# Conv inputs in buffers of their own and half products between the two halves of a unit's input in a state-space kernel

## The chip, the cores and the metric

The kernel runs on one core of a Trainium2 chip. The metric is the time of one execution on the device in microseconds, lower is better. TensorE (PE) does the matrix products, VectorE (DVE) the recurrence, ScalarE (ACT) activations and copies, GpSimd (POOL) elementwise products and the issue of accumulating transfers, SyncE (SP) the other transfers.

## The reference

One sequence of 4096 steps of width 256 goes through two Mamba layers, each added to its input, then a layer norm, then a mixture of eight experts and a second layer norm. The change touches the Mamba layers only:

```python
xz = x_normed @ in_w.T ; xb, z = split(xz)            # 256 -> 2 x 512
xb = silu(conv1d(xb, 4 taps, per channel) + conv_b)
delta, Bm, Cm = split(xb @ xp_w.T)                    # 16, 16, 16
delta = softplus(delta @ dt_w.T + dt_b)
dA = exp(delta[..., None] * -exp(a_log))
mi = delta[..., None] * Bm * xb[..., None]
for t in range(L):
    v = 0.6 * v + mi[t]
    h = dA[t] * h + v
    y[t] = sum_n(h * C[t])
out = ((y + D * xb) * silu(z)) @ out_w.T
```

## The kernel before

Each layer's sequence is cut into 16 chunks of 256 steps (`TC`), so 32 chunks are worked through, c = 0 to 31. The 512 channels are four heads of 128 (`ET`), the 256 steps four blocks of 64 (`NB`), so a chunk has 16 **units** u, with head `u // 4` and block `u % 4`. There is no scheduler: every engine has its own loop `main(g, c)` and runs its list in the order in which it stands. PE and DVE and POOL run one thing per unit, and a table `items` with rows (slot, kind, step) says which further steps stand at each unit. The kind says for which chunk: own is c, front c+1, pre c+2, back c-1, late c-2. ACT and SP have plain lists.

At a unit PE multiplies the decaying inputs (`v_unit`, L823): four products on 64 rows each, as two pairs. The two of a pair run side by side on the two halves of the array's rows. The second pair writes the two banks the other way round, so PE waits between the pairs for `v_half_done`. The result `pv` has two buffers; the input of unit u waits until the scan of unit u-2 has ended. DVE then adds the carried state and runs two scans (L998) over it and `da`, the exponentials that ACT wrote. POOL multiplies by C (L1099) and issues three accumulating transfers a head that add 16 states down to 2; `n_sum` (L838) adds the last two to the seed `D * x` which ACT wrote into `pY` (`seed`, L425), and DVE multiplies by `silu(z)` (`gate`).

Between the inputs of the units PE also computes the input side of later chunks. The products go through two PSUM buffers `pp` in a fixed order of jobs; a job needs the read of the job before the last by ACT (`ring`). The chain for one chunk is: `x_transpose`, `xnT_scale` (ACT), `x_part(0)`, `x_part(1)`, `xb_copy` (ACT, L469), four `conv` steps (one a head, each four products with the taps as diagonal weights, L724), `conv_out` (ACT), `xc_silu` (ACT), `x_proj` (L746), `dbc_copy` (ACT), `dt_proj` (L756), `softplus_in` and `softplus_ln` (ACT) with `softplus_sum`, `correction`, `step_size`, `step_input` on DVE, and last the transposes `u_block(0)` to `u_block(3)` with `mid_state`, copied by `ut_copy` and `mid_copy`. `exps(et, n0, n1)` are ACT's exponentials for head et and states n0 to n1; the last part ends with two small copies (L589, L591), for which DVE waits at the end of the head before. They can start when `n_sum(et)` of the chunk before has read `da`.

Two buffers have two tenants. `tmp1` (`t1`) holds the outputs of `conv_out` and then softplus's and `step_input`'s values, which the u blocks transpose. `tmp3` holds the conv inputs `xb` and then softplus's 1 + exp (`t3`).

Of the kernel before, what the change touches and what calls it, by code (L numbers as in the profile page):

```python
# [53 lines left out]
B_ROW, DT_ROW, C_ROW = 32, 64, 80  # L54
# [11 lines left out]
P_DTB = P_CB + ET  # L66
P_DP = P_DTB + ET
# [34 lines left out]
def job_xt(g, k):  # L102

    return JOBS * g - (0 if k == 0 else 2 if k == 1 else 6)


def job_x(g, k, i):

    return JOBS * g + (1 + i if k == 0 else i - 1 if k == 1 else (-5, -2)[i])


def job_conv(g, k, i):

    return JOBS * g + i + (3 if k == 0 else 1)


def job_xp(g):

    return JOBS * g + 5


def job_dt(g, i):

    return JOBS * g + 6 + i


def job_u(g, k, b):

    return JOBS * g + (8 + b if k in (0, GC - 1) else (10, 11, 13, 14)[b])


def job_z(g, c, i):

    return JOBS * g + i + (12 if c == GC - 1 else 17)


def build_mamba(nc, ins, seq):

    with ExitStack() as ctx:
# [21 lines left out]
        xk = sb("xk", [P, TC])  # L161
# [74 lines left out]
        AHEAD = {"own": 0, "front": 1, "pre": 2, "back": -1, "late": -2}  # L236
# [21 lines left out]
        def _(sp):  # L258
# [17 lines left out]
            def load_x(g, c):  # L276
                if c:

                    sp.wait_ge(s["proj_done"], job_xt(g - 1, c - 1) + 1)
                    take_waits(sp, s["waited_sp"])  # L280
                if c <= NC:
                    sp.wait_ge(s["x_copied"], 16)
                if c >= NC:
                    sp.wait_ge(s["xo_stored"], 16 * (g - (NC - 1)))
                    take_waits(sp, s["waited_sp"])
                sp.dma_start(x_in[:], seq[bass.ds(g * TC, TC), :].rearrange(
                    "(j p) d -> p j d", p=P)).then_inc(s["x_loaded"], 16)

            def store_c(g, c):
                q = c % 2  # L290
                sp.wait_ge(s["proj_read"], job_xp(g) + 1)
# [48 lines left out]
            def main(g, c):  # L340
                if c == NC - 2:

                    sp.wait_ge(s["proj_done"], job_x(NC - 1, NC - 1, 1) + 1)
                    load_w_x(1)
                for kind, f in items:
                    d = 3 if kind == "pre2" else AHEAD[kind]
                    if f is load_c and c == NC - 2:

                        sp.wait_ge(s["proj_done"], job_dt(NC - 1, 1) + 1)
                        load_w_xp(1)  # L350
                    if f is load_c and c == NC - 1:

                        sp.wait_ge(s["proj_done"], job_z(NC - 1, NC - 1, 1) + 1)
# [8 lines left out]
            def front(g, c):  # L362
                sp.wait_ge(s["proj_done"], job_xt(0, 0) + 1)
# [15 lines left out]
        def _(act):  # L379
# [28 lines left out]
            def set_next_diag(g, c):  # L408

                if c == NC - 2:  # L410
                    act.wait_ge(s["proj_done"], job_conv(NC - 1, NC - 1, 1) + 1)
                    set_diag(1)

            def seed(et):


                def f(g, c):
# [4 lines left out]
                    if et == ET - 1:  # L422
                        act.wait_ge(s["xk_done"], g + 1)
                    of = xk[:] if et == ET - 1 else xc[c % 2][:, et, :]
# [4 lines left out]
            def square(g, c):  # L429
                act.wait_ge(s["x_loaded"], 16 * (g + 1))  # L430
                for j in range(TJ):
                    i = act.activation(xnT[c % 2][:, j, :], x_in[:, j, :], ACT.Square,
                                       accum_out=ssq[:, j:j + 1])
                i.then_inc(s["sq_done"], 1)

            def x_norm(g, c):
                act.wait_ge(s["sq_done"], g + 1)
# [9 lines left out]
            def halo_front(g, c):  # L447
                if c:
                    act.wait_ge(s["dl_done"], g)
# [4 lines left out]
            def xnT_scale(g, c):  # L454
                q, j = c % 2, job_xt(g, c)
                slot = job_xt(0, c) % 2
                if c >= 2:
                    act.wait_ge(s["proj_done"], job_z(g - 2, c - 2, 1) + 1)
# [6 lines left out]
            def xb_copy(i):  # L465
                def f(g, c):
                    slot = job_x(0, c, i) % 2
                    act.wait_ge(s["proj_done"], job_x(g, c, i) + 1)
# [4 lines left out]
            def z_silu(i):  # L473
                def f(g, c):
                    q, slot = c % 2, job_z(0, c, i) % 2
                    if i == 0 and c >= 2:
                        act.wait_ge(s["gate_done"], ET * (g - 1))
                    act.wait_ge(s["proj_done"], job_z(g, c, i) + 1)
# [4 lines left out]
            def halo_keep(g, c):  # L483
                act.wait_ge(s["proj_read"], job_x(g, c, 1) + 1)
# [3 lines left out]
            def conv_out(i):  # L488
                def f(g, c):
                    slot = job_conv(0, c, i) % 2  # L490
                    act.wait_ge(s["proj_done"], job_conv(g, c, i) + 1)
                    for e in range(2):
                        et = 2 * i + e
                        o = act.activation(t1[:, et, :], pp[slot][:, e, :], ACT.Identity,  # L494
# [4 lines left out]
            def xc_silu(g, c):  # L499
                q = c % 2  # L500
                act.wait_ge(s["proj_read"], job_conv(g, c, 1) + 1)
                if c >= 2:
                    act.wait_ge(s["seeded"], ET * (g - 1) - 1)
                    act.wait_ge(s["xk_done"], g - 1)
                act.activation(xc[q][:], t1, ACT.Silu).then_inc(s["xc_done"], 1)

            def keep_xc(g, c):
                if c:
                    act.wait_ge(s["seeded"], ET * g)
                act.activation(xk[:], xc[c % 2][:, ET - 1, :], ACT.Copy).then_inc(s["xk_done"], 1)  # L510
# [4 lines left out]
            def dbc_copy(g, c):  # L515
                act.wait_ge(s["proj_done"], job_xp(g) + 1)
                if c:
                    act.wait_ge(s["c_stored"], 16 * g)
                act.activation(dbc[:, :, TIME_ROW:KU], flat[job_xp(0) % 2][0:DBC, 0:TC].rearrange(
                    "p (b t) -> p b t", b=NB), ACT.Copy).then_inc(s["proj_read"], 1)  # L520

            def softplus_in(g, c):
# [24 lines left out]
            def ut_copy(b):  # L547


                def f(g, c):  # L550
                    q, j = c % 2, job_u(0, c, b)
                    if b == 0 and c >= 2:
                        act.wait_ge(s["v_done"], NU * (g - 1))
                    act.wait_ge(s["proj_done"], job_u(g, c, b) + 1)
# [11 lines left out]
            def mid_copy(g, c):  # L566

                q, j = c % 2, job_u(0, c, NB - 1)
# [26 lines left out]
            def front(g, c):  # L595
# [17 lines left out]
                for f in (xnT_scale, halo_front, xb_copy(0), xb_copy(1), halo_keep, conv_out(0)):  # L613
                    f(1, 1)

            items = [("front", conv_out(1)),
                     ("own", exps(1, 0, N)),
                     ("own", z_silu(0)),
                     ("own", z_silu(1)),
                     ("back", seed(2)),  # L620
                     ("back", keep_xc),
                     ("front", xc_silu),
                     ("pre", square),
                     ("own", exp_ln),
                     ("front", dbc_copy),
                     ("pre", x_norm),
                     ("own", exps(2, 0, 8)),
                     ("front", softplus_in),
                     ("back", seed(3)),
                     ("own", exps(2, 8, 12)),  # L630
                     ("front", softplus_ln),
                     ("own", exps(2, 12, N)),
                     ("pre", xnT_scale),
                     ("own", exps(3, 0, 8)),
                     ("own", seed(0)),
                     ("own", set_next_diag),
# [1100 lines left out]
```

## Time and profile before

| | us |
|---|---|
| median of three runs | 2723.3 (2721.6 to 2725.2) |
| the profiled execution | 2718.5 |
| its span, first to last instruction | 2716.7 |
| PE busy in the span | 2268.7 (84%) |
| DVE, POOL, ACT busy | 1915.5, 1913.9, 1796.5 |
| span from 0 to 124, 124 to 2200, 2200 to the end | 124, 2076, 517 |

The first stretch is the front of the first chunk and chunk 0, the middle the repeated chunks, and the last the drain of the scan and the experts, which the change leaves alone. In the views that follow, times count from the start of the span. A row of the timeline merges neighbouring instructions of one line. A product in this precision is recorded as two (x8 is four products). The square brackets hold how long the engine was idle ahead of the row and on whom it waited. A row's start less the start before gives the time that a piece takes in the queue, which is less than its duration where neighbours overlap.

### The profile page before, as it was taken

Reading aid. Unit: us, or ns where it says so; the run is one execution under the profiler, and the core shown is the slowest. Engines: PE = TensorE matmul, PEld = TensorE weight load, DVE = VectorE, ACT = ScalarE, POOL = GpSimd, SP = SyncE. Lnnn points to the kernel's source line nnn. Section 1 sums busy time; section 2 is a strip of 40 time slices with the busy share of each in tenths; the row PEclk is TensorE's granted clock in tenths of the full one; section 3 lists DMA queues with packets and bytes.
Section 4 is the critical chain, followed back from the end, with each engine's and each line's share of the span. In section 5 each row is a group of like instructions: output and inputs, shape, how many; then the busy total and the mean of one; then the engine's idle time right before and its main releaser. Section 6 shows DMA issues by size and latency. Waiting matters only on the chain. (4 is left out here: it accounts for less than half of the span.)

```text
span 2716.7 us, 35616 instructions
## 1 busy us (share of the span) xinstructions
PE 2268.7 (84%) x10344; PEld 1306.0 (48%) x10344; DVE 1915.5 (71%) x3026; ACT 1796.5 (66%) x4082; POOL 1913.9 (70%) x1039
## 2 busy tenths in 40 slices
PE   6888888888888888888888888888888874439994
PEld 3444444444444444544444444444444433426662
DVE  1777777787777778777777777777777783562222
ACT  5777777777777778777777777777777752202223
POOL 0677777777777777777777777777777781017773
PEclk7889999999999999999999999999999886559997
DMA  4588888888888888888888888888888898304556
GB/s 136 85 145 150 148 152 147 150 148 151 150 150 150 150 149 163 154 148 159 152 152 151 150 150 150 150 150 150 150 150 150 148 164 221 124 16 94 103 102 153
DMA packets 294127, 388.05 MB, mean 143 GB/s; under 512 B 16800, under 2 KB 206496, under 8 KB 293984
## 3 DMA queue, kind: packets, MB, share of 16 engines
q0 software_dynamic: 215120, 255.89, 61.7%
q1 hardware_dynamic: 77344, 130.65, 14.4%
q8 instruction: 39, 0.64, 0.1%
q10 hardware_dynamic: 1584, 0.54, 0.1%
q14 instruction: 40, 0.33, 0.0%
HBM read 122.26 MB, written 34.08 MB: 58 GB/s over the span
## 5 line engine op out<-in xcount | busy, mean ns | idle before, releaser
L1099 POOL TENSOR_TENSOR da<-da,cb 128x1024 f32<-128x1024 f32 x512 | 1387.8, 2710 | 430.1 <-DVE hlast L1011 228.6
L998 DVE TENSOR_TENSOR_SCAN da<-da,pv 128x512 f32<-128x512 f32 x1024 | 1193.9, 1208 | 17.7
L823 PE MATMUL pv<-mv,ut 64*128 64x256 f32 x4096 | 754.0, 450 | 206.2 <-DVE da L998 171.8
L584 ACT ACTIVATE da<-dl,rate 128x256 f32<-128x256 f32 x2048 | 850.0, 496 | 18.1 <-PE pY L838 10.5
L823 PEld LDWEIGHTS pv<-mv,ut 64*128 64x128 f32 x4096 | 329.0, 195 | 613.7 <-DVE da L998 265.2
L992 DVE TENSOR_TENSOR pv<-pv,first 128x16 f32<-128x16 f32 x512 | 91.5, 179 | 360.9 <-PE pv L823 353.1
L694 PE MATMUL pp<-xnT,w_in 128*128 128x256 f32 x1024 | 287.2, 429 | 1.9 <-ACT xnT L461 1.9
L694 PEld LDWEIGHTS pp<-xnT,w_in 128*128 128x128 f32 x1024 | 208.1, 214 | 81.8 <-issue 50.6
L724 PE MATMUL pp<-tmp,wdiag 128*128 128x256 f32 x1024 | 245.9, 388 | 0.0
L724 PEld LDWEIGHTS pp<-tmp,wdiag 128*128 128x128 f32 x1024 | 186.7, 189 | 82.9 <-issue 60.6
L1107 POOL DMA_DIRECT2D da<-da x128 | 166.2, 1299 | 83.4 <-POOL da L1099 82.3
L1130 POOL DMA_DIRECT2D da<-da x128 | 212.3, 1659 | 5.1 <-DMA da<-da 4.7
L1646 POOL DMA_INDIRECT x2s<-x_table,token x64 | 62.0, 969 | 207.3 <-DVE gate L1594 187.4
L838 PE MATMUL pY<-da,ident 128*128 128x256 f32 x512 | 146.2, 410 | 55.8 <-DMA da<-da 30.1
L1118 POOL DMA_DIRECT2D da<-da x128 | 165.2, 1291 | 7.7 <-DMA da<-da 7.7
L559 ACT ACTIVATE ut<-pp 96x512 f32<-96x512 f32 x126 | 74.5, 591 | 128.7 <-PE pp L794 126.0
L838 PEld LDWEIGHTS pY<-da,ident 128*128 128x128 f32 x512 | 91.8, 195 | 115.7 <-issue 96.7
L1323 ACT ACTIVATE xeT<-pX 128x512 f32<-128x512 f32 x32 | 17.6, 595 | 194.4 <-PE pX L1410 194.4
L791 PE MATMUL pp<-ut,mv 128*16 128x512 f32 x252 | 134.3, 615 | 6.5 <-ACT ut L557 2.1
L1657 POOL DMA_INDIRECT x_total<-x2s,token x64 | 120.0, 1875 | 27.5 <-issue 18.9
L469 ACT ACTIVATE tmp<-pp 128x512 f32<-128x512 f32 x64 | 38.2, 597 | 142.0 <-PE pp L694 142.0
L494 ACT ACTIVATE tmp<-pp,prm 128x256 f32<-128x256 f32 x128 | 53.6, 470 | 115.9 <-PE pp L724 115.1
(163 smaller groups left out, 2835.0 us busy)
## 6 DMA issues: line engine op xcount, KB each, us to landing
da<-da POOLq DMA_DIRECT2D x128, 1024.0 KB, 8.3
cb<-c_rows SPq DMA_DIRECT2D x128, 512.0 KB, 5.8
da<-da POOLq DMA_DIRECT2D x128, 512.0 KB, 5.9
da<-da POOLq DMA_DIRECT2D x128, 256.0 KB, 6.9
xo<-seq SPq DMA_DIRECT2D x32, 256.0 KB, 4.4
seq<-xo SPq DMA_DIRECT2D x32, 256.0 KB, 2.2
w<-in_w SPq DMA_DIRECT2D x16, 512.0 KB, 5.4
x_in<-seq SPq DMA_DIRECT2D x31, 256.0 KB, 2.8
```

The source lines that it names most:

```text
L584: ins_ = act.activation(da[et][:, :, n, :], dl[q][:, et, :].rearrange("p (b t) -> p b t", b=NB), ACT.Exp, scale=rate[c // NC][:, et, n:n + 1])
L694: mm = pe.matmul(pp[slot][:, e, :], w_in[:, k, m:m + P], xnT[q][:, k, :], start=(k == 0), stop=(k == DK - 1))
L724: mm = pe.matmul(pp[slot][:, e, :], wdiag[:, et, k, :], xb[:, et, k:k + TC], start=(k == 0), stop=(k == TAPS - 1))
L791: mm = pe.matmul(flat[slot][0:N, :], mv[from_q][from_b][:, :, HT], ut[from_q][from_b][:], start=True, stop=True)
L823: return pe.matmul(pv[u % 2][:, to, k * HT:(k + 1) * HT], ut[q][b][rows, et * P:(et + 1) * P], mv[q][b][rows, to, 0:HT], start=True, stop= ...
L838: mm = pe.matmul(pY[:, 0:TC], ident[:], da[et][:, :, n, :], start=False, stop=(n == LEFT - 1), skip_group_check=True)
L998: dve.tensor_tensor_scan(a[:, to], a[:, to], v[:, to], 0.0, ALU.mult, ALU.add).then_inc(s["scan_done"], 1)
L1099: pool.tensor_tensor(h, h, cb[:, b, :], ALU.mult).then_inc(s["p_done"], 1)
L1107: pool.dma_start(to[:, :, 0:N // 2, :], to[:, :, N // 2:N, :], accum_op=ALU.add).then_inc(s["halves_added"], 16)
L1118: pool.dma_start(da[et][:, :, 0:N // 4, :], da[et][:, :, N // 4:N // 2, :], accum_op=ALU.add).then_inc(s["quarters_added"], 16)
L1130: pool.dma_start(da[et][:, :, 0:N // 8, :], da[et][:, :, N // 8:N // 4, :], accum_op=ALU.add).then_inc(s["eighths_added"], 16)
L1657: pool.indirect_dma_start(total, bass.IndirectOffsetOnAxis(ap=token[:, e, g:g + 1], axis=0), oe[q][:, g, :], None, compute_op=ALU.add).the ...
```

## The change

- `xb`, `t3` and the outputs of `conv_out` (`cv`) get buffers of their own, and `square` writes to `squares` and not into `xnT`. So `halo_front` no longer waits for `step_size`, and conv work of chunk c+2 may stand ahead of softplus work of chunk c+1. `xk` keeps two heads and is written by `keep_xc` in the chunk itself.
- All jobs of the input side are reordered: z, x_proj, dt, x_transpose, x, conv, u. The conv steps of chunk c+2 move from units 14 to 0 to units 7 to 10, x_part from 10 and 13 to 6 and 7, x_transpose from 7 to 5, x_proj from 4 to 3, dt_proj from 5 to 4, z_part from 2 and 3 to 0 and 1, out_proj from 5 and 6 to 2.
- `v_unit` becomes `v_first` and `v_second`. In nine units a half step (two products) stands between them (table `amid`), and its other half behind them. Steps are cut in halves for this. No product is added or taken away.
- The bias of dt becomes a row of the dt weights, against a row of ones that `dbc_copy` adds. `softplus_in` then reads both heads of a buffer at once: four operations of 512 columns in place of eight of 256.
- ACT's list follows: z_silu and xc_silu first, exps(1) in two parts around dbc_copy, xb_copy and halo_keep ahead of exps(3), conv_out inside and behind it, and square and x_norm at the end, one chunk further ahead. seed(2) stands behind exps(1).
- DVE's softplus steps move one unit forward, to 6, 7 and 8, and the residual from 7 to 4. POOL's and SP's lists keep their order; load_x waits for x_transpose and store_xo for the residual, which now stand earlier.

```diff
-        tmp3 = sb("tmp3", [P, ET * (TC + TAPS - 1)])
-        xb = tmp3[:, :].rearrange("p (e t) -> p e t", e=ET)
-        t3 = tmp3[:, 0:ET * TC].rearrange("p (e t) -> p e t", e=ET)
+        xb = sb("xb", [P, ET, TC + TAPS - 1])
+        t3_ = sb("t3", [P, ET, TC])
+        t3 = t3_[:]
+        cv = sb("cv", [P, ET, TC])
...
             def halo_front(g, c):
                 if c:
-                    act.wait_ge(s["dl_done"], g)
+                    act.wait_ge(s["proj_done"], job("conv", g - 1, c - 1, 1) + 1)
...
                 for i in range(2):
-                    for e in range(2):
-                        et = 2 * i + e
-                        bias = prm[c // NC][:, P_DTB + et:P_DTB + et + 1]
-                        act.activation(t1[:, et, :], pp[j % 2][:, e, :], ACT.Abs, bias=bias)
-                        last = act.activation(dl[q][:, et, :], pp[j % 2][:, e, :], ACT.Relu, bias=bias)
-                    last.then_inc(s["proj_read"], 1)
+                    act.activation(t1[:, 2 * i:2 * i + 2, :], pp[j % 2][:], ACT.Abs)
+                    act.activation(dl[q][:, 2 * i:2 * i + 2, :], pp[j % 2][:], ACT.Relu).then_inc(s["proj_read"], 1)
...
-                part(0, 0)
-                part(1, 1).then_inc(s["v_half_done"], 1)
+                v_part(g, c, u, 0, 0)
+                v_part(g, c, u, 1, 1).then_inc(s["v_half_done"], 1)
+
+            def v_second(g, c, u):
                 pe.wait_ge(s["v_half_done"], NU * g + u + 1)
-                part(0, 1)
-                part(1, 0).then_inc(s["v_done"], 1)
+                v_part(g, c, u, 0, 1)
+                v_part(g, c, u, 1, 0).then_inc(s["v_done"], 1)
...
+            amid = [(0, "own", z_part(0, 0)),
...
+                    (6, "pre", x_part(0, 0)),
...
             def main(g, c):
-                table = slots(items, g, c)
+                table, halfway = slots(items, g, c), slots(amid, g, c)
                 for u in range(NU):
-                    v_unit(g, c, u)
+                    v_first(g, c, u)
+                    for f in halfway.get(u, []):
+                        f()
+                    v_second(g, c, u)
```

PE, units 6 to 8 of chunk 1, before (L823 is a unit's input, L694 x_part, L838 n_sum, L769 b_transpose, L686 x_transpose):

```order
L823 MATMUL pv0<-mv12,ut12 128x8x32 x4
L823 MATMUL pv1<-mv13,ut13 128x8x32 x4
L686 MATMUL pp0<-ident,x_in 128x128 x4
L823 MATMUL pv0<-mv10,ut10 128x8x32 x4
L838 MATMUL pY<-da3,ident 128x256 x2
L823 MATMUL pv1<-mv11,ut11 128x8x32 x4
L769 MATMUL pD<-ident,dbc 128x96 x4
```

The same units in the changed kernel (L813 is a unit's input, L687 x_part, L718 conv, L841 n_sum):

```order
L813 MATMUL pv0<-mv12,ut12 128x8x32 x2
L687 MATMUL pp1<-xnT1,w_in 128x256 x2
L813 MATMUL pv0<-mv12,ut12 128x8x32 x2
L687 MATMUL pp1<-xnT1,w_in 128x256 x2
L813 MATMUL pv1<-mv13,ut13 128x8x32 x2
L687 MATMUL pp0<-xnT1,w_in 128x256 x2
L813 MATMUL pv1<-mv13,ut13 128x8x32 x2
L687 MATMUL pp0<-xnT1,w_in 128x256 x2
L718 MATMUL pp1<-xb,wdiag 128x256 x4
L813 MATMUL pv0<-mv10,ut10 128x8x32 x2
L718 MATMUL pp1<-xb,wdiag 128x256 x2
```

x_part and the first conv now stand in these units, and halves of them stand inside the inputs.

ACT from dbc_copy of chunk 2 on, before (L519 dbc_copy, L534 and L535 softplus_in, L425 a seed, L545 softplus_ln):

```order
L519 ACTIVATE dbc<-pp1 96x4x64
L438 ACTIVATE ln_ssq<-ssq,eps_col 128x2
L441 ACTIVATE rstd<-ln_ssq 128x2
L444 ACTIVATE x_in<-x_in,rstd 128x256 x2
L584 ACTIVATE da2<-dl1,rate0 128x4x64 x8
L534 ACTIVATE tmp1<-pp0,prm0 128x256
L535 ACTIVATE dl0<-pp0,prm0 128x256
```

and in the changed kernel (L513 dbc_copy, L414 a seed, L526 and L527 softplus_in, L529 and L533 its exp and one-plus, L453 xnT_scale):

```order
L513 ACTIVATE dbc<-pp1,prm0 96x4x64
L577 ACTIVATE da1<-dl1,rate0 128x4x64 x6
L582 ACTIVATE a01<-da1 128x64
L584 ACTIVATE da1<-zcol 128x64
L414 ACTIVATE pY<-xk,prm0 128x256
L526 ACTIVATE tmp1<-pp0 128x512
L527 ACTIVATE dl0<-pp0 128x512
L526 ACTIVATE tmp1<-pp1 128x512
L527 ACTIVATE dl0<-pp1 128x512
L529 ACTIVATE tmp1<-tmp1 128x1024
L533 ACTIVATE t3<-tmp1,one_col 128x1024
L453 ACTIVATE xnT1<-pp0,prm0 128x256 x2
```

Six exponentials of head 1 and the seed now stand between dbc_copy and softplus_in, where eight of head 2 and x_norm stood.

Further down ACT's list, the conv inputs (before, L452 halo_front, L469 xb_copy; the seed is seed(0)):

```order
L461 ACTIVATE xnT1<-pp0,prm0 128x256 x2
L584 ACTIVATE da3<-dl1,rate0 128x4x64 x8
L425 ACTIVATE pY<-xc1,prm0 128x256
L452 ACTIVATE tmp3<-halo 128x4x3
L469 ACTIVATE tmp3<-pp1 128x2x256
L584 ACTIVATE da3<-dl1,rate0 128x4x64 x8
```

and changed (L538 softplus_ln, L444 halo_front, L461 xb_copy; the seed is seed(3)):

```order
L453 ACTIVATE xnT1<-pp0,prm0 128x256 x2
L577 ACTIVATE da2<-dl1,rate0 128x4x64 x8
L538 ACTIVATE tmp1<-t3 128x1024
L414 ACTIVATE pY<-xk,prm0 128x256
L577 ACTIVATE da2<-dl1,rate0 128x4x64 x8
L582 ACTIVATE a02<-da2 128x64
L584 ACTIVATE da2<-zcol 128x64
L444 ACTIVATE xb<-halo 128x4x3
L461 ACTIVATE xb<-pp1 128x2x256
L461 ACTIVATE xb<-pp0 128x2x256
```

Both copies of the conv inputs stand behind all of head 2's exponentials and softplus_ln; one of them stood amid head 3's.

## Rows read from the trace of the kernel before

**Rows 1.** The page's busy times: us, share of the span, instructions, by engine.

```profile
PE 2268.7 (84%) x10344; PEld 1306.0 (48%) x10344; DVE 1915.5 (71%) x3026; ACT 1796.5 (66%) x4082; POOL 1913.9 (70%) x1039
```

**Rows 2.** Windows: busy us by engine, then granted clock, DMA share, GB/s; one chunk.

```profile
755.33:823.60 68.27, 60.55 (x282) 33.49 (x281) 54.30 (x81) 52.27 (x120) 54.03 (x29) 0.95 0.85 150
```

**Rows 3.** Timeline of PE, same stretch: start, us, line, shapes, count, idle before.

```profile
769.70 1.13 PE L838 MATMUL pY<-da,ident 128*128 128x256 f32 x4 [0.85 <-ACT pY L425]
771.10 1.97 PE L746 MATMUL pp<-xc,w_xp 128*96 128x256 f32 x8 [0.27 <-ACT xc L505]
...
787.72 1.47 PE L823 MATMUL pv<-mv,ut 64*128 64x256 f32 x8 [2.48 <-DVE da L998]
...
792.63 2.52 PE L823 MATMUL pv<-mv,ut 64*128 64x256 f32 x8 [2.96 <-DVE da L998]
795.07 2.91 PE L694 MATMUL pp<-xnT,w_in 128*128 128x256 f32 x8
797.91 1.47 PE L823 MATMUL pv<-mv,ut 64*128 64x256 f32 x8
...
826.83 1.03 PE L838 MATMUL pY<-da,ident 128*128 128x256 f32 x4
827.79 2.67 PE L823 MATMUL pv<-mv,ut 64*128 64x256 f32 x16
```

**Rows 4.** Timeline of PE's weight loads: inputs of units 1 to 3.

```profile
760.29 0.73 PEld L823 LDWEIGHTS pv<-mv,ut 64*128 64x128 f32 x8 [0.47 <-PE pv L823]
761.49 0.30 PEld L823 LDWEIGHTS pv<-mv,ut 64*128 64x128 f32 x4 [0.47 <-PE pv L823]
762.12 1.59 PEld L694 LDWEIGHTS pp<-xnT,w_in 128*128 128x128 f32 x8 [0.33 <-issue]
764.04 0.30 PEld L823 LDWEIGHTS pv<-mv,ut 64*128 64x128 f32 x4 [0.33 <-issue]
```

**Rows 5.** Timeline of DVE: softplus_sum, unit 7's add, the wait for head 2's copies.

```profile
782.20 3.01 DVE L929 TENSOR_TENSOR dl<-dl,tmp 128x1024 f32<-128x1024 f32 x1
785.13 0.17 DVE L992 TENSOR_TENSOR pv<-pv,first 128x16 f32<-128x16 f32 x1
...
788.69 0.18 DVE L980 TENSOR_TENSOR first<-a,hlast 128x16 f32<-128x16 f32 x1 [1.03 <-ACT da L591]
```

**Rows 6.** Timeline of ACT: dbc_copy to xb_copy, and the layer's diagonals.

```profile
773.18 0.38 ACT L519 ACTIVATE dbc<-pp 96x256 f32<-96x256 f32 x1
...
774.83 3.29 ACT L584 ACTIVATE da<-dl,rate 128x256 f32<-128x256 f32 x8
778.03 0.45 ACT L534 ACTIVATE tmp<-pp,prm 128x256 f32<-128x256 f32 x1
...
781.02 1.06 ACT L538 ACTIVATE tmp<-tmp 128x1024 f32<-128x1024 f32 x1
782.11 1.15 ACT L540 ACTIVATE tmp<-tmp,one_col 128x1024 f32<-128x1024 f32 x1
783.17 0.46 ACT L425 ACTIVATE pY<-xk,prm 128x256 f32<-128x256 f32 x1
...
785.24 1.06 ACT L545 ACTIVATE tmp<-tmp 128x1024 f32<-128x1024 f32 x1
786.20 1.69 ACT L584 ACTIVATE da<-dl,rate 128x256 f32<-128x256 f32 x4
...
788.42 0.82 ACT L461 ACTIVATE xnT<-pp,prm 128x256 f32<-128x256 f32 x2
...
798.02 0.60 ACT L469 ACTIVATE tmp<-pp 128x512 f32<-128x512 f32 x1 [3.11 <-PE pp L694]
...
1068.53 4.77 ACT L398 ACTIVATE wdiag<-ident,prm 128x128 f32<-128x128 f32 x16
```

**Rows 7.** Windows of 2 us: the granted clock is the third number from the end.

```profile
720.00:722.00 2.00, 1.45 (x12) 0.67 (x8) 1.51 (x5) 1.97 (x7) 1.18 (x1) 0.97 1.04 183
1042.00:1044.00 2.00, 0.00 (x0) 0.00 (x0) 1.97 (x6) 1.89 (x4) 1.14 (x3) 1.00 0.35 43
```

More of the change, by code:

```diff
@@ L53 @@
 DBC = 96
-B_ROW, DT_ROW, C_ROW = 32, 64, 80
+B_ROW, C_ROW, DT_ROW = 32, 48, 64
 PAD = 32
@@ L234, in chunks @@
             return run
-        AHEAD = {"own": 0, "front": 1, "pre": 2, "back": -1, "late": -2}
+        AHEAD = {"own": 0, "front": 1, "pre": 2, "far": 3, "back": -1, "late": -2}
         def there(kind, c):
@@ L612, in front @@
                 mid_copy(0, 0)
-                for f in (xnT_scale, halo_front, xb_copy(0), xb_copy(1), halo_keep, conv_out(0)):
+                for f in (xnT_scale, halo_front, xb_copy(0), xb_copy(1), halo_keep, conv_out(0), conv_out(1)):
                     f(1, 1)
-            items = [("front", conv_out(1)),
-                     ("own", exps(1, 0, N)),
-                     ("own", z_silu(0)),
+                square(2, 2)
+                x_norm(2, 2)
+            items = [("own", z_silu(0)),
                      ("own", z_silu(1)),
-                     ("back", seed(2)),
[L621 to L626, printed above, removed]
+                     ("front", xc_silu),
+                     ("own", exp_ln),
+                     ("own", exps(1, 0, 10)),
+                     ("front", dbc_copy),
+                     ("own", exps(1, 10, N)),
+                     ("back", seed(2)),
+                     ("own", set_next_diag),
+                     ("front", softplus_in),
+                     ("pre", xnT_scale),
                      ("own", exps(2, 0, 8)),
-                     ("front", softplus_in),
+                     ("front", softplus_ln),
                      ("back", seed(3)),
[L630 to L636, printed above, removed]
+                     ("own", exps(2, 8, N)),
                      ("pre", halo_front),
                      ("pre", xb_copy(0)),
-                     ("own", exps(3, 8, N)),
+                     ("pre", xb_copy(1)),
+                     ("pre", halo_keep),
+                     ("own", keep_xc),
+                     ("own", exps(3, 0, 4)),
+                     ("pre", conv_out(0)),
+                     ("own", seed(0)),
+                     ("own", exps(3, 4, N)),
+                     ("pre", conv_out(1)),
                      ("front", ut_copy(0)),
@@ L642, in _ @@
                      ("front", exps(0, 0, 4)),
-                     ("pre", xb_copy(1)),
-                     ("pre", halo_keep),
                      ("front", ut_copy(2)),
-                     ("front", exps(0, 4, 10)),
+                     ("own", seed(1)),
+                     ("front", exps(0, 4, 8)),
                      ("front", ut_copy(3)),
-                     ("own", seed(1)),
-                     ("front", exps(0, 10, 13)),
+                     ("front", exps(0, 8, 12)),
                      ("front", mid_copy),
-                     ("front", exps(0, 13, N)),
-                     ("pre", conv_out(0))]
+                     ("front", exps(0, 12, N)),
+                     ("far", square),
+                     ("far", x_norm)]
             def main(g, c):
@@ L740, in x_proj @@
[L740 to L748 removed]
+                    slot = at("z", c, i) % 2
@@ L855, in f, with whole @@
                             pe.wait_ge(s["w_out_loaded"], 16)
-                    for e in range(ET):
+                    for e in range(2 * part, 2 * part + 2):
                         mm = pe.matmul(pD[:, j * D:(j + 1) * D], y[q][:, e, j * P:(j + 1) * P],
                                        w_out[:, e, :], start=(e == 0), stop=(e == ET - 1))
-                    if j == TJ - 1:
+                    if j == TJ - 1 and part == 1:
                         mm.then_inc(s["out_done"], 1)
                 return f
+            def whole(f, *which):
+                return [f(*which, part) for part in range(2)]
             def front(g, c):
-                for f in (x_transpose, x_part(0), x_part(1), conv(0), conv(1), conv(2), conv(3), x_proj, dt_proj,
-                          b_transpose):
+                project_and_conv = [f for i in range(2) for f in whole(x_part, i)]
+                project_and_conv += [f for et in range(ET) for f in whole(conv, et)]
+                for f in [x_transpose] + project_and_conv + whole(x_proj) + [dt_proj, b_transpose]:
                     f(g, c)
```

319 lines of the change are left out of this document (174 added, 145 removed).

## The prediction

> **What bounds the kernel now.** I read the page's busy shares first: TensorE (PE) 84%, the other three 66 to 71% [rows 1]. That is an average over two programs in a row, so the next view is one repeated chunk. In the timeline the first product of a chunk stands 68.27 us after the one before, in chunk after chunk, and in such a chunk PE is busy 60.5 us, VectorE (DVE) 54.3, ScalarE (ACT) 52.3, GpSimd 54.0, with a granted clock of 0.95 and a DMA share of 0.85 [rows 2]. Nothing is full. So the third view is what PE waits for [rows 3]: 0.85 and 0.27 us in unit 4 for ACT, then 2.48 and 2.96 us ahead of the inputs of units 9 and 10 for DVE's scan. Ahead of the second one the granted clock falls to 0.5, and the input of unit 10 and the projection behind it take 2.44 and 2.84 us from start to start, where they take 1.40 and 1.92 at full clock [rows 4]. So the low clock costs 1.04 + 0.92 = 2.0 us on the path. Elsewhere (units 13 to 0) it is DVE that waits, because PE has two or three projections queued ahead of a unit's input. PE's own work at full clock is 68.27 - 6.56 (the four waits) - 2.0 = 59.7 us a chunk.
>
> **The new order, step by step.** I follow one repeated chunk, with t = 0 where PE starts the input of unit 0. All prices are starts of one row to starts of the next.
>
> *The split input.* A unit's input is two pairs of products. Between 760.29 and 761.49 lie a second pair with another unit behind it and that unit's first pair, 1.20 us: 0.43 and 0.77. With full-height work behind it the second pair takes 0.63 [rows 4]. So the wait inside a unit costs 0.34 us. A projection (four products) adds 1.92 [rows 4], a two-product group 0.96 (n_sum, 826.83 to 827.79 [rows 3]) and about 0.1 more ahead of an input. In the new order a split unit is 0.63 + 1.06 + 0.63, its other half 1.06: 3.38 against 1.40 + 1.92 = 3.32. The half product fills the inner wait, but the array changes twice more between half-height and full-height weights, 0.2 us each time. Bounds for a split: -0.34 (the changes are free) to +0.1 us. I take +0.06, since the half has n_sum's very shape. Nine units are split: PE's own work goes from 59.7 to about 60.3.
>
> The weight load is where this shows: it sits idle 0.33 us ahead of each group that follows a unit's input [rows 4]. [...] No run here shows a split yet.
>
> *PE, units 0 to 3.* Work after the inputs is even: units take 4.3, 3.4, 5.2 and 3.4 us, and x_proj of the next chunk is complete at t = 16.2. Nothing waits: ACT comes from square and x_norm, now at the end of its loop, and z_silu and xc_silu end at 9.3, where x_proj wants xc at 13.6.
>
> *ACT from 16.2.* ACT has done ten exponentials of head 1 by 14.6 and stands at dbc_copy. From there on every step waits for the one before it, and the sum runs over two engines [rows 6, 3]: dbc_copy 0.38; exponentials 10 to 15 and the two small copies 3.03 (2.22 for four, 0.40 for each more); seed(2) 0.46. This seed now stands behind exps(1), and n_sum(2) needs it, so PE waits in unit 4 from 17.8 to 20.1 with dt_proj and the input of unit 5 queued behind. n_sum(2) 0.96, dt_proj to its third product 0.85. Then softplus_in: eight operations took 778.03 to 781.02, 2.99 us; now four of 512 columns, each 0.5 to 0.6 as xb_copy's (798.02), 2.1. That is the one clear saving, 0.9 us, from the bias as a row of ones. Exp 1.09, one-plus 1.06, xnT_scale 0.71 (ends at 27.0; x_part(0,0) in unit 6 waits for it, 2.2 us), eight exponentials 3.20, ln 0.96, seed(3) 0.46, eight exponentials with copies 3.84, halo_front 0.20, xb_copy(0) 0.60. Sum 19.9: xb_copy(0) ends at 36.1. The ln needs DVE's softplus_sum, now in unit 6. DVE waits for the copies of head 1 until 19.8, then residual, units 4 and 5 at 2.53 + 0.2 each, gate(2) and the 2.93 of the sum [rows 5]: it ends at 29.6, and ACT is there at 30.2. This is late by nothing, with 0.6 us in hand.
>
> *PE, unit 7.* conv(0) now stands here and needs xb_copy(0). PE's work from unit 4 on is 3.4 + 2.0 + 3.4 + 3.4 = 12.2 us. It reaches conv(0) at 33.1, and waits 3.0 us more. So between x_proj and conv(0) PE does 12.2 us of work in 19.9. In the kernel before, conv stood in units 14 to 0, and xb_copy(0) in ACT's exps(3) had a whole unit of cover; that cover is gone.
>
> *The rest of the chunk.* From conv(0) to the next x_proj PE has 60.3 - 12.2 = 48.1 us. I went through the waits: scans end 1.4 us or more before the input that needs their buffer; exps(3) waits for n_sum(3) in unit 8 (42.2) and is complete at 50.7, needed at 55; the u copies end 0.2 to 1.2 us before the u blocks want them, the last one (mid_state) being the tightest; exps(0) of the next chunk is 1.6 us late for DVE, and DVE has made that up by unit 1. eighths land well ahead of their n_sum, as GpSimd's list has not moved. SP's load_x is released in unit 5 and not 7, and store_xo after unit 4's residual and not 7's; both have half a chunk of cover.
>
> **The sum.** 19.9 + 48.1 = 68.0 us a chunk at full clock. PE now idles in three stretches, 2.3, 2.2 and 3.0 us, 7.5 in all where it was 6.6, with 5 to 6 us of work between. What idle time does to the clock the windows show [rows 7]: 1042 to 1044, with no work at all, stayed at 1.00, one of 2.48 us was followed by the fall at the end of 720 to 722. The third new one is longer than either. I take one low stretch a chunk on the path at the price of today's, 2.0 us; bounds none and two (4.0). That gives 70.0 us, 1.8 more than 68.27. There are 32 chunks, the first and last differ, so I count 30: 54 us. The sixteen copies for the second layer's diagonals (4.77 us [rows 6]) move onto ACT's path once, ahead of softplus_in; they count 3. The profiled execution is 2718.5 us with a span of 2716.7; the median of the runs is 4.8 above it. The forecast on the median is 2723.3 + 57 = **2780 us**. What follows the chunks is untouched.
>
> **The rivals.**
> *The clock holds* (chance 0.20). The same 68.0 us, and no low stretch on the path: the three idle stretches are apart, where today's two are 2.2 us apart. 2723.3 - 0.27 x 30 + 3 = 2718 us, 18 either way from 0.6 us of error a chunk: faster 0.08, same 0.06, slower 0.06.
> *The split pays* (0.14). The changes of weights hide under the running pairs and each split gives back 0.34; seven of the nine lie between conv(0) and x_proj, 0.4 x 7 = 2.8 us below my sum. With one low stretch 67.2 a chunk, 2694 us; with none 65.2, 2634. For it: 0.47 us in which the load waits for the pair in each unit. Against it: the 0.33 before each group.
> *The spread is worth what it looks* (0.08). ACT is ahead after all, and a chunk is PE's 60.3 plus 2 of waits: 62.3, which is 2547 us. Against it: the 19.9 above is bare durations, and DMA, 0.85 of 68.27 = 58 us, would be 0.93 full.
> *Two low stretches* (0.16). The low clock also meets n_sum(2) and dt_proj, which now sit in ACT's path, and again conv(0). 68.0 + 4.0 = 72.0, 3.7 x 30: 2835 us.
> That the change does not do what it says, that is, that the half product covers no waiting, is no case by itself: it is 0.06 a split in my own sum.
> The forecast has 0.42, its own range 2745 to 2815.
>
> **How the numbers follow.** A measurement of this kernel tells about 0.2% (5.4 us) from no change. Faster: 0.08 + 0.14 + 0.08 = 0.30. Same: 0.06. Slower: 0.06 + 0.42 + 0.16 = 0.64. Range: 2665 to 2835 leaves out the spread at its full worth, half of the split's case and the upper half of the two low stretches, 0.2 in all.
>
> **What would show it.** In a repeated chunk of the changed kernel: n_sum(2) waits about 2.3 us for ACT's seed; x_part(0,0) in unit 6 waits about 2 us for xnT_scale; conv(0) in unit 7 waits about 3 us for xb_copy; DVE hardly waits in units 12 to 15; PE's busy time is about 60, its clock 0.5 somewhere in units 7 to 9. The step fails if conv(0) does not wait, if a split unit with its halves takes 3.0 and not 3.4, or if the clock stays at 1.00. A wait ahead of mid_state or in the u blocks would add to the sum, since nothing covers it.

## The result and the profile after

The changed kernel takes 2777.7 us (median of 4, 2774.9 to 2785.0) where the kernel before takes 2722.4: a ratio of 1.0208, 95% interval 1.0185 to 1.0231. It is 55 us slower; the forecast was 57 more. The profiled execution has a span of 2782.9 us and is the slowest of the four, 7 us above the median.

The page's busy times and the windows of one chunk and of the repeated stretch, for the changed kernel. They answer to [rows 1, 2]:

```profile
PE 2403.8 (86%) x10344; PEld 1326.9 (48%) x10344; DVE 1899.4 (68%) x3026; ACT 1772.1 (64%) x3962; POOL 1979.1 (71%) x1039
```

```profile
750.21:820.53 70.32, 65.46 (x281) 34.37 (x280) 53.65 (x82) 51.49 (x117) 55.98 (x29) 0.90 0.83 147
...
130.00:2200.00 2070.00, 1903.68 (x8191) 1000.30 (x8188) 1568.30 (x2371) 1514.44 (x3422) 1645.91 (x822) 0.91 0.82 147
```

The chunk takes 70.32 us, was 68.27. (Over 30 chunks of the two profiled executions the mean is 70.65, was 68.44.) PE is 4.9 us busier in it with the same products (281 records, 282 before): the difference is mostly the clock, 0.90 against 0.95. In the repeated stretch the clock went from 0.95 to 0.91 on average. At the low level the clock is 0.5, so this is the share of low time going from 10% to 18%, some 7 us a chunk to some 13.

The timeline of PE from unit 4 to conv(0) in unit 7, which answers to [rows 3]; the chunk's first product stands at 768.39:

```profile
784.84 1.47 PE L813 MATMUL pv<-mv,ut 64*128 64x256 f32 x8
789.02 2.07 PE L841 MATMUL pY<-da,ident 128*128 128x256 f32 x4 [2.71 <-ACT pY L414]
791.02 2.08 PE L757 MATMUL pp<-dbc,w_dt 32*128 32x256 f32 x8
793.03 2.52 PE L813 MATMUL pv<-mv,ut 64*128 64x256 f32 x8
795.48 1.11 PE L680 MATMUL pp<-ident,x_in 128*128 128x128 f32 x4
796.52 1.23 PE L813 MATMUL pv<-mv,ut 64*128 64x256 f32 x4
798.25 2.07 PE L687 MATMUL pp<-xnT,w_in 128*128 128x256 f32 x4 [0.50 <-ACT xnT L453]
800.25 1.23 PE L813 MATMUL pv<-mv,ut 64*128 64x256 f32 x4
...
807.28 1.97 PE L718 MATMUL pp<-xb,wdiag 128*128 128x256 f32 x8 [1.08 <-ACT xb L461]
```

All three waits are there, for the three releasers that the prediction named: the seed (L414), xnT_scale (L453), xb_copy (L461). The two later ones are shorter than forecast, because the clock falls in the first wait. From start to start n_sum(2) takes 2.00 us, and from dt_proj's start to softplus_in's it takes 2.11, where these take 1.06 and 1.17 at full clock (e6_warm, below): 1.9 us in all. The windows (PE's busy time is the second number, the granted clock the third from the end) show the fall and the return:

```profile
786.00:788.00 2.00, 0.32 (x4) 0.00 (x0) 0.48 (x1) 1.97 (x6) 0.69 (x1) 1.00 0.46 69
788.00:790.00 2.00, 0.98 (x2) 0.84 (x3) 1.26 (x5) 0.86 (x3) 0.91 (x1) 0.59 1.20 174
...
800.00:802.00 2.00, 2.00 (x7) 1.01 (x7) 0.44 (x2) 2.00 (x5) 1.71 (x1) 0.50 1.16 120
802.00:804.00 2.00, 2.00 (x11) 1.26 (x10) 2.00 (x2) 2.00 (x6) 0.00 (x0) 1.00 0.99 270
```

ACT's timeline over the same stretch, which answers to [rows 6]:

```profile
785.03 0.47 ACT L513 ACTIVATE dbc<-pp,prm 96x256 f32<-96x256 f32 x1 [1.57 <-PE pp L745]
...
788.43 0.46 ACT L414 ACTIVATE pY<-xk,prm 128x256 f32<-128x256 f32 x1
793.13 0.60 ACT L526 ACTIVATE tmp<-pp 128x512 f32<-128x512 f32 x1 [4.24 <-PE pp L757]
...
795.23 1.06 ACT L529 ACTIVATE tmp<-tmp 128x1024 f32<-128x1024 f32 x1
...
806.56 1.07 ACT L461 ACTIVATE xb<-pp 128x512 f32<-128x512 f32 x2
...
813.54 1.71 ACT L577 ACTIVATE da<-dl,rate 128x256 f32<-128x256 f32 x4 [5.07 <-PE pY L841]
```

From dbc_copy (785.03) to the end of xb_copy(0), seen in conv(0)'s start at 807.28, lie 22.25 us: 20.36 at full clock, where the sum had 19.9, and 1.9 of low clock on n_sum(2) and dt_proj. ACT writes the seed at 788.4 and stands still for 4.24 us, while PE answers at half speed. The rest of this chunk, 70.32 - 22.25 = 48.1, is the 48.1 of the forecast.

This chunk is one of those in which the clock costs most. In 29 chunks of the stretch the way from dbc_copy to conv(0) takes 20.36 to 22.57 us, 21.84 on average. So the low clock costs about 1.5 us a chunk on the path, and the rest of a chunk is 48.8 us on average.

PE's waits over 130 to 2200 us (line waited for, total us, times, longest):

```profile
PE pY L841 <- ACT pY L414: 72.6, 27, 2.7
PE pp L718 <- ACT xb L461: 35.7, 27, 2.8
PE pY L841 <- DMA da<-da: 25.0, 22, 4.5
PE pp L687 <- ACT xnT L453: 18.4, 29, 2.5
```

The third row was in no forecast: n_sum waits for the accumulating transfers. Before the change, over 124 to 2200 us, it read:

```profile
PE pY L838 <- DMA da<-da: 6.5, 3, 2.3
```

That is 18.5 us more in the profiled execution, mostly at n_sum(1). The two largest in the middle of the stretch, 4.12 and 3.23 us, stand in the two longest chunks, 77.4 and 75.1 us from dt_proj to dt_proj.

### The profile page after: what moved, and what is told of

It is laid out like the page before. It is cut to its first block and busy times, and to the rows that moved or that the text cites. A ratio compares the mean times of both kernels' runs of the same rounds, so it can differ in the third digit from the quotient of the medians.

```text
span 2782.9 us, 35571 instructions
## 1 busy us (share of the span) xinstructions
PE 2403.8 (86%) x10344; PEld 1326.9 (48%) x10344; DVE 1899.4 (68%) x3026; ACT 1772.1 (64%) x3962; POOL 1979.1 (71%) x1039
## 5 line engine op out<-in xcount | busy, mean ns | idle before, releaser
L1123 POOL TENSOR_TENSOR da<-da,cb 128x1024 f32<-128x1024 f32 x512 | 1425.6, 2784 | 417.6 <-DVE first L1027 255.7
L813 PE MATMUL pv<-mv,ut 64*128 64x256 f32 x4096 | 792.3, 467 | 29.2 <-DVE da L1022 13.1
L813 PEld LDWEIGHTS pv<-mv,ut 64*128 64x128 f32 x4096 | 338.8, 202 | 479.3 <-issue 271.2
L687 PE MATMUL pp<-xnT,w_in 128*128 128x256 f32 x1024 | 327.3, 448 | 21.4 <-ACT xnT L453 21.4
L718 PE MATMUL pp<-xb,wdiag 128*128 128x256 f32 x1024 | 284.0, 407 | 37.2 <-ACT xb L461 36.9
L841 PE MATMUL pY<-da,ident 128*128 128x256 f32 x512 | 163.4, 448 | 125.1 <-ACT pY L414 75.1
L687 PEld LDWEIGHTS pp<-xnT,w_in 128*128 128x128 f32 x1024 | 197.1, 214 | 143.2 <-issue 80.7
L718 PEld LDWEIGHTS pp<-xb,wdiag 128*128 128x128 f32 x1024 | 181.2, 193 | 127.0 <-issue 62.4
L841 PEld LDWEIGHTS pY<-da,ident 128*128 128x128 f32 x512 | 100.5, 212 | 187.6 <-issue 133.5
L1027 DVE TENSOR_TENSOR first<-a,da 128x16 f32<-128x16 f32 x384 | 124.5, 324 | 13.1
L860 PE MATMUL pD<-w_out,y 128*128 128x256 f32 x512 | 129.7, 398 | 0.5 <-DVE y L1047 0.5
```

The costliest lines, as they stand in the source:

```text
L687: mm = pe.matmul(pp[slot][:, e, :], w_in[:, k, m:m + P], xnT[q][:, k, :], start=(k == 0), stop=(k == DK - 1))
L718: mm = pe.matmul(pp[slot][:, e, :], wdiag[:, et, k, :], xb[:, et, k:k + TC], start=(k == 0), stop=(k == TAPS - 1))
L813: return pe.matmul(pv[u % 2][:, to, k * HT:(k + 1) * HT], ut[q][b][rows, et * P:(et + 1) * P], mv[q][b][rows, to, 0:HT], start=True, stop= ...
L841: mm = pe.matmul(pY[:, 0:TC], ident[:], da[et][:, :, n, :], start=False, stop=(n == LEFT - 1), skip_group_check=True)
L860: mm = pe.matmul(pD[:, j * D:(j + 1) * D], y[q][:, e, j * P:(j + 1) * P], w_out[:, e, :], start=(e == 0), stop=(e == ET - 1))
L1123: pool.tensor_tensor(h, h, cb[:, b, :], ALU.mult).then_inc(s["p_done"], 1)
```

## The experiments

All of them edit the changed kernel. The ratios below are to the kernel before; 0.0208 is 55 us, and with 30 chunks 0.001 of ratio is 0.09 us a chunk.

**e1_seed: the seed first.**

```diff
                      ("own", exp_ln),
+                     ("back", seed(2)),
                      ("own", exps(1, 0, 10)),
                      ("front", dbc_copy),
                      ("own", exps(1, 10, N)),
-                     ("back", seed(2)),
```

> seed(2) moved ahead of exps(1) in ScalarE's list, nothing else. My theory (a chain over ScalarE from dbc_copy to xb_copy, lengthened by the seed that n_sum(2) and dt_proj wait for): n_sum(2) no longer waits 2.7 us, softplus_in starts when exps(1) ends, and the chain is 2.3 us shorter. A chunk takes 65.7 us if the clock holds and 67.7 with one low stretch at conv(0); about 2670 us, 2640 to 2700. Rival 1 (the many changes between unit inputs and half products are what costs): nothing changes, 2778. Rival 2 (the chain is set by x_proj and DVE, not by the seed): the wait moves from n_sum(2) to x_part(0) and conv(0), under 1 us a chunk is won, 2750 to 2778.

Measured: 0.9915 (0.9892 to 0.9938), 2694 us. One row moved in ScalarE's list wins 80 us, 2.7 a chunk, and takes the changed kernel below the kernel before. PE's waits over 130 to 2080 us of this kernel (line waited for, total us, times, longest):

```profile
PE pp L718 <- ACT xb L461: 44.7, 27, 3.1
PE pv L813 <- DVE da L1022: 36.0, 29, 2.1
PE pp L687 <- ACT xnT L453: 34.0, 29, 2.1
PE pY L841 <- DMA da<-da: 29.5, 27, 3.7
```

The seed's row is gone (it was 72.6 us in 27 waits in the changed kernel). Some 2.3 us of chain and 1.5 of low clock stood there, and 2.7 came back. For what did not come back the trace has two candidates. The clock now falls behind other waits: x_part(0) takes 2.0 us from start to start, for 1.06 at full clock, in eleven chunks, and conv(0) 3.3 to 3.7, for 1.90, in seven. And PE waits 36.0 us for DVE's scan, where the changed kernel had 0.3. The mean clock of the stretch is 0.96. The first rival, which held the fragmentation guilty, falls.

**e2_xb: xb_copy(0) earlier.**

```diff
                      ("back", seed(3)),
-                     ("own", exps(2, 8, N)),
                      ("pre", halo_front),
                      ("pre", xb_copy(0)),
+                     ("own", exps(2, 8, N)),
                      ("pre", xb_copy(1)),
```

> halo_front and xb_copy(0) moved ahead of the second half of exps(2) in ScalarE's list, nothing else. My theory (ScalarE's chain up to xb_copy sets the chunk, together with the low clock): conv(0) no longer waits, TensorE sets the pace from n_sum(2) on; the wait for seed(2), 2.7 us, and its low clock stay. 1.3 us a chunk in the changed kernel's waits, up to 3.0 at full clock: 2690 to 2740. Rival (DVE, which then gets head 2's copies 0.8 us later, takes the place): 2770 or more.

Measured: 1.0034 (1.0010 to 1.0058), 2732 us: 47 us won, 1.6 a chunk. conv(0) no longer waits for ACT at all, the seed's wait stays (76.6 us in 28) and the mean clock is 0.91 as in the changed kernel.

**e7_both: the two together.**

> The moves of e1_seed and e2_xb together. If both links are parts of one chain, the gains add up: in e1_seed conv(0) still waits 1.65 us a chunk (44.7 us in 27 waits), which goes, and x_part(0)'s wait of 1.2 us stays: 2694 - 50 = 2645, 2630 to 2665. If one had hidden the other, it stays near 2694.

Measured: 0.9655 (0.9634 to 0.9677), 2628 us, just below the range expected. The two alone win 0.029 and 0.017 of ratio, together 0.055. Neither hides the other: they are links of one chain, and the second is worth more once the first is gone (0.026 against 0.017). Why it is worth more than the sum, no run shows by itself.

**e6_warm: work that nobody reads, in the wait for the seed.**

```diff
+            def warm(g, c):
+                slot = at("dt", c, 0) % 2
+                pe.wait_ge(s["proj_read"], job("xp", g, c) + 1)
+                for k in range(4):
+                    pe.matmul(pp[slot][:, k % 2, :], ident[:], w_out[:, k % ET, :], start=True, stop=True)
...
+                     (4, "front", warm),
                      (4, "back", n_sum(2)),
```

> Four products on TensorE that nobody reads, between the input of unit 4 and n_sum(2), inside the 2.7 us in which TensorE waits for seed(2). They are extra work; no wait of the kernel goes away. If the low clock after that wait costs what the trace shows (n_sum(2), dt_proj and the inputs of units 5 and 6 at half speed, 2 us on ScalarE's chain), a chunk goes from 70.3 to 68.3 to 69 us and the time to 2715 to 2745, where the clock stays high; n_sum(2) still waits about 0.9 us. Rival (the low clock is hidden behind ScalarE): no change, 2778, or slower by the products.

Measured: 1.0073 (1.0047 to 1.0099), 2739 us. Four products more a chunk make the kernel 37 us faster, 1.2 us a chunk. PE's timeline in this kernel:

```profile
778.62 1.99 PE L755 MATMUL pp<-w_out,ident 128*128 128x256 f32 x8
781.40 1.13 PE L847 MATMUL pY<-da,ident 128*128 128x256 f32 x4 [0.79 <-ACT pY L414]
...
788.73 1.59 PE L687 MATMUL pp<-xnT,w_in 128*128 128x256 f32 x4 [2.52 <-ACT xnT L453]
...
797.76 1.97 PE L718 MATMUL pp<-xb,wdiag 128*128 128x256 f32 x8 [1.23 <-ACT xb L461]
```

n_sum(2) runs at full clock (1.13 for what took 2.07), and now x_part(0) waits 2.52 us, close to the 2.2 that the sum gave for a clock that holds. In that wait the clock falls instead: the window 788 to 790 has 0.82, but x_part(0) and the input behind it, which it slows, have conv(0)'s wait of 1.23 us still ahead of them. The mean clock of the stretch is 0.97. From dbc_copy to conv(0) it takes 20.34 to 20.37 us in 28 of 29 chunks, where the changed kernel takes 21.84 on average: 1.4 us, against the 1.2 of the times. So the low clock cost 1.2 to 1.5 us a chunk where it stood.

**e3_whole: the split undone.** The rows of `amid` go behind the whole input of their unit.

```diff
-            amid = [(0, "own", z_part(0, 0)),
...
+            amid = []
...
-            items = [(0, "own", z_part(0, 1)),
+            items = [(0, "own", z_part(0, 0)),
+                     (0, "own", z_part(0, 1)),
```

> The split is undone: both halves of each step stand behind the whole input of the unit, all else as changed. My theory: a split unit with its halves takes 3.39 us, a whole one 1.40 + 1.92 = 3.32, so nine units give 0.6 us a chunk back at most, 2760 to 2778. Rival (splitting is what made the kernel slower): 55 us come back, 2723. Opposite rival (the half products cover real waiting): 0.34 x 9 = 3 us a chunk lost, 2870.

Measured: 1.0129 (1.0089 to 1.0169), 2754 us, a little below the range expected. 0.8 of a percent comes back, 21 us or 0.7 us a chunk, where 9 x 0.06 = 0.54 us was the price of the splits. With the intervals of both ratios it is 0.3 to 1.1 us. A split unit in the changed kernel (unit 10), and the same unit whole in e3:

```profile
746.82 0.70 PE L813 MATMUL pv<-mv,ut 64*128 64x256 f32 x4
747.46 1.13 PE L718 MATMUL pp<-xb,wdiag 128*128 128x256 f32 x4
748.52 0.70 PE L813 MATMUL pv<-mv,ut 64*128 64x256 f32 x4
749.15 1.13 PE L718 MATMUL pp<-xb,wdiag 128*128 128x256 f32 x4
750.21 1.47 PE L813 MATMUL pv<-mv,ut 64*128 64x256 f32 x8
```

```profile
802.24 1.47 PE L813 MATMUL pv<-mv,ut 64*128 64x256 f32 x8
803.65 1.99 PE L718 MATMUL pp<-xb,wdiag 128*128 128x256 f32 x8
805.57 1.47 PE L813 MATMUL pv<-mv,ut 64*128 64x256 f32 x8
```

750.21 - 746.82 = 3.39 against 805.57 - 802.24 = 3.33. The clock moves as well: in e3 it falls a little later, so that dbc_copy to conv(0) takes 21.43 us on average over 29 chunks, 0.4 less than in the changed kernel. The time of e3 does not tell the two apart.

**e9_eight: softplus_in in eight operations**, two per buffer and head, without a bias operand.

```diff
-                    act.activation(t1[:, 2 * i:2 * i + 2, :], pp[j % 2][:], ACT.Abs)
...
+                    for e in range(2):
+                        et = 2 * i + e
+                        act.activation(t1[:, et, :], pp[j % 2][:, e, :], ACT.Abs)
...
```

> softplus_in of the changed kernel in eight operations of 256 columns in place of four of 512, the bias still in the product. The four took 2.1 us in the changed kernel and eight took 2.99 before. If they lie on the chain that sets the chunk, 0.9 us a chunk is lost, 27 us: 2795 to 2815. Rival (ScalarE's slack hides them): 2778.

Measured: 1.0232 (1.0211 to 1.0253), 2790 us against the forecast of 2795 to 2815: a miss. By the ratios it is 6 us or 0.2 us a chunk above the changed kernel, and the two intervals overlap, so that the time alone does not tell it from no change. The trace shows why it is not 27:

```profile
810.00 0.38 ACT L528 ACTIVATE tmp<-pp 128x256 f32<-128x256 f32 x1 [4.24 <-PE pp L760]
810.28 0.38 ACT L529 ACTIVATE dl<-pp 128x256 f32<-128x256 f32 x1
810.54 0.39 ACT L528 ACTIVATE tmp<-pp 128x256 f32<-128x256 f32 x1
...
811.87 0.45 ACT L529 ACTIVATE dl<-pp 128x256 f32<-128x256 f32 x1
812.35 1.06 ACT L532 ACTIVATE tmp<-tmp 128x1024 f32<-128x1024 f32 x1
```

In the kernel before, with the bias operand, they stand further apart (the first is at 778.03 in [rows 6]):

```profile
778.38 0.45 ACT L535 ACTIVATE dl<-pp,prm 128x256 f32<-128x256 f32 x1
778.74 0.46 ACT L534 ACTIVATE tmp<-pp,prm 128x256 f32<-128x256 f32 x1
```

Eight take 2.35 us (810.00 to 812.35), not 2.99: about 0.27 from start to start where the operations before took about 0.36. The expectation took the old price for them. Four take 2.10. So 0.64 of the 0.9 us comes from the bias operand that is gone, and 0.25 from the wider operations. These 0.25 are on the chain: where the clock is low for all of n_sum(2) and dt_proj, dbc_copy to conv(0) takes 22.5 us in e9 and 22.25 in the changed kernel. 0.25 x 30 = 7.5 us agrees with the times. The Trainium skill (ScalarE: Activation LUTs, What ACT_TABLE_LOAD costs) gives about 93 ns for each per-partition pointer operand; the rows here say 0.08 to 0.09, and agree.

**e4_order: what the chain asks for.** seed(2) and all of exps(1) ahead of dbc_copy, xnT_scale right behind the four operations (for which softplus_in is cut into softplus_relu and softplus_exp), both xb_copy before seed(3) and the second half of exps(2).

```diff
                      ("own", exp_ln),
-                     ("own", exps(1, 0, 10)),
-                     ("front", dbc_copy),
-                     ("own", exps(1, 10, N)),
                      ("back", seed(2)),
+                     ("own", exps(1, 0, N)),
+                     ("front", dbc_copy),
                      ("own", set_next_diag),
-                     ("front", softplus_in),
+                     ("front", softplus_relu),
                      ("pre", xnT_scale),
+                     ("front", softplus_exp),
                      ("own", exps(2, 0, 8)),
                      ("front", softplus_ln),
-                     ("back", seed(3)),
-                     ("own", exps(2, 8, N)),
                      ("pre", halo_front),
                      ("pre", xb_copy(0)),
                      ("pre", xb_copy(1)),
                      ("pre", halo_keep),
+                     ("back", seed(3)),
+                     ("own", exps(2, 8, N)),
```

> ScalarE's list reordered on top of the change: seed(2) and all of exps(1) ahead of dbc_copy, xnT_scale right behind the four softplus operations (ahead of exp and one-plus), and halo_front, both xb_copy and halo_keep ahead of the second half of exps(2). My theory: all three waits of TensorE go, since dt_proj's wait for dbc_copy is hidden by n_sum(2); a chunk takes TensorE's own 60.4 us and 2 to 3 us of waits, 62.5 to 64 us; 2550 to 2600 us. Rival (DMA, at 0.83 of 70.3 us = 58 us a chunk, becomes the bound, or GpSimd at 56): 65 us and more, 2620 to 2680. Rival (the chain is not what sets the chunk): 2750 or more.

Measured: 0.9513 (0.9491 to 0.9534), 2589 us. Windows of one chunk, and PE's timeline over the same places as above:

```profile
756.86:820.38 63.52, 59.88 (x281) 31.65 (x280) 53.88 (x82) 51.72 (x118) 55.23 (x30) 1.00 0.89 162
```

```profile
793.43 1.48 PE L819 MATMUL pv<-mv,ut 64*128 64x256 f32 x8
794.84 1.13 PE L847 MATMUL pY<-da,ident 128*128 128x256 f32 x4
796.13 1.13 PE L763 MATMUL pp<-dbc,w_dt 32*128 32x256 f32 x8 [0.17 <-issue]
...
800.19 1.13 PE L693 MATMUL pp<-xnT,w_in 128*128 128x256 f32 x4 [0.30 <-ACT xnT L453]
...
807.13 1.97 PE L724 MATMUL pp<-xb,wdiag 128*128 128x256 f32 x8 [0.73 <-ACT xb L461]
```

The three waits are 0, 0.30 and 0.73 us, the clock stays at 1.00, and this chunk is PE's 59.9 us and 3.6 without work. The rival that DMA takes over does not come about: its share is 0.89 in the chunk, and the chunks of the profiled execution take 64.1 us on average, not 65 or more.

**e5_order_whole: e4_order with the split undone.**

> e4_order with the split undone. e3_whole gave 0.7 us a chunk back in a kernel with idle time; here TensorE is the bound, so the 0.06 us a split and nothing else should come back: 2589 - 9 x 0.06 x 30 = 2573, 2565 to 2580. Rival (the half products let the scan's buffers be used earlier, or even out the pace, once nothing else waits): 2600 or more.

Measured: 0.9554 (0.9513 to 0.9595), 2593 us: a miss, not the 0.006 less that I expected; the intervals of the two overlap. With the other waits gone the split costs nothing that can be measured. The rows still price a split at 0.06 us of PE's work. Here PE's waits are longer in their place: over about the same stretch 32.5 us for xb_copy where e4_order has 19.7, and 25.3 for DVE's scan where it has 17.3.

**e8_nsum and e10_nsum_whole: n_sum(1) one unit later.** In e4_order the largest wait left was n_sum for the accumulating transfers, 51.1 us in 36 waits. gate(1) moves with it on DVE.

```diff
-                     (0, "back", n_sum(1)),
                      (1, "own", z_part(1, 1)),
+                     (1, "back", n_sum(1)),
...
-            items = [(1, "back", gate(1)),
+            items = [(2, "back", gate(1)),
```

> e4_order with n_sum(1) one unit later on TensorE (1 in place of 0) and gate(1) one unit later on DVE (2 in place of 1). In e4_order the largest wait left on TensorE is n_sum's for the accumulating transfers, 51 us in 36 waits, 1.5 us in most chunks at n_sum(1). If that is on the path: 2589 - 40 = 2550, 2545 to 2565. If GpSimd or DMA (0.88 busy) sets the pace, the wait only moves: 2580 to 2600.

> e8_nsum with the split undone. If a split costs 0.06 us of TensorE's time and TensorE is the bound, 16 us come back: 2540. If the halves even out the pace of the inputs once the other waits are gone, as e5_order_whole (no gain over e4_order) leaves possible: 2556 or more. I lean to 2550 to 2565.

Measured: 0.9392 (0.9376 to 0.9407), 2556 us, and with the split undone 0.9382 (0.9352 to 0.9412), 2558 us. The wait for the accumulating transfers falls to 29.1 us in 26 waits, and the time with it. This is the fastest version of the study, 6% below the kernel before, with the splits or without.

## Why the prediction was right

- *The bound of the kernel before and its sum.* Right in the mechanism, closer in the number than its terms are. The chunk of 70.0 us is 70.32 in the trace, and its two parts, 19.9 + 2.0 and 48.1, are 22.25 and 48.1 there. On average over the stretch they are 21.84 and 48.8. In the first part two errors cancel: the chain at full clock is 20.36 and not 19.9 (0.3 of it because dt_proj needs 1.17 us until softplus_in starts, not 0.85), and the low clock costs 1.5 on average and not 2.0. That was luck.
- *"Eighths land well ahead of their n_sum."* Wrong. These are the accumulating transfers: 25.0 us in 22 waits, where the kernel before had 6.5 in 3. It is a part of the 0.7 us by which the rest of a chunk exceeds 48.1. e8_nsum moves n_sum(1) a unit back and wins 33 us in the better order.
- *The seed behind exps(1).* Right in place, 2.71 us for 2.3. e1_seed shows that it is on the chain: 80 us.
- *xb_copy behind exps(2), ahead of conv(0).* Right in place. Its wait is 0.2 to 2.8 us, 1.3 on average, where 3.0 was forecast, because in most chunks the low clock has slowed PE's own way there. e2_xb shows it is on the chain, and e7_both that the two are one chain.
- *x_part(0) waits for xnT_scale.* 0.50 us here and 18.4 us in 29 waits of the stretch, forecast 2.2 each. The same cause; in e6_warm, where the clock holds that far, it is 2.52.
- *One low stretch on the path, 2.0 us.* The number of stretches is right in most chunks, the size a little high, the place wrong, so that the size is partly luck. The forecast had it in units 7 to 9, with conv(0)'s wait the longest. In 28 of 29 chunks it slows n_sum(2) or dt_proj in unit 4, which the prediction named only in the case of two low stretches. conv(0) is slowed in six (2.9 to 3.4 us from start to start for 1.90), so that a second low stretch is the exception. "The clock holds" did not come about. e6_warm takes the stretch away in unit 4 and measures 1.2 us a chunk net of the low time that follows elsewhere.
- *PE's busy time about 60.* It is 65.5 us: the 60.3 of the sum are at full clock, and the low stretch of 13 us (789 to 802) makes the same products longer. Most of that is hidden behind ScalarE's chain.
- *The copies for the second layer's diagonals, 3 us once.* Too much: they take 4.77 us (from 1068.34), but in a stretch in which ScalarE would have stood still for 4.2, and dbc_copy to conv(0) takes 22.56 us there and not 22.25.
- *The split, +0.06 us.* The rows have 3.39 against 3.33. The kernel without it is 0.3 to 1.1 us a chunk faster (e3_whole), the one in the better order no different (e5, e10). "The split pays" is refuted for these kernels.
- *softplus_in, 0.9 us less.* Right: 793.13 to 795.23 is 2.10. The reason was only half told, as e9_eight shows.
- *softplus_sum, 2.93 us in unit 6.* Wrong: it takes 1.22 us in the changed kernel. The forecast had DVE 0.6 us ahead of ScalarE's ln with it, so the term was worth nothing either way.
- *"The spread is worth what it looks".* It got 8%, and as a statement on this kernel it was rightly low. e4_order shows that the spread was sound: 63.5 us in its chunk, where that rival had 62.3. What spoiled it was ScalarE's list.
- *The arithmetic.* 70.0 less 68.27 is 1.7 and not 1.8, which is 52 us for 30 chunks and not 54. This changes nothing.

## What to carry to other kernels

When steps are spread evenly over one engine, walk the other engine's list at the new times: a step that is moved earlier asks for its inputs earlier, and each of them stands in a queue. Look for the short operation (here a seed of 0.46 us) that stands behind long ones and lets two engines answer each other. A wait of TensorE can cost twice: here one of 2.71 us was followed by the clock of 0.5, and where the work behind it was on the chain that cost up to 1.9 us more.

## What I had not expected

- Four useless products in a wait made the kernel 1.3% faster (e6_warm), by keeping the clock at full for the two steps behind it.
- DVE's softplus_sum, 128x1024 plus 128x1024, took 3.01 us before [rows 5] and 1.22 us after, with the same shape. Before, it started 0.44 us into GpSimd's product (from 782.20 in [rows 5]):

```profile
781.76 2.37 POOL L1099 TENSOR_TENSOR da<-da,cb 128x1024 f32<-128x1024 f32 x1 [0.82 <-DVE first L1003]
```

After, it starts 0.18 us ahead of it. The rows of GpSimd and DVE in the changed kernel:

```profile
798.46 3.26 POOL L1123 TENSOR_TENSOR da<-da,cb 128x1024 f32<-128x1024 f32 x1 [1.22 <-DVE first L1027]
```

```profile
798.28 1.22 DVE L953 TENSOR_TENSOR dl<-dl,tmp 128x1024 f32<-128x1024 f32 x1
```

GpSimd's product takes 3.26 us here where it takes 2.35 in others of its rows. So the one that comes second seems to wait for the other; the same durations return in all but one chunk of each trace. No run tried that by itself.
- A bias operand costs ScalarE 0.09 us an operation; folding it into the product took 0.64 us off the chain, more than halving the number of operations.
